# Two mixtures of experts: weight loads begun by SP, row tiles moved by ScalarE

### What is the reference?

```python
x = x + _L0_attn_ref(_layernorm(x), ...)
x = x + _L0_xattn_ref(_layernorm(x), ctx_2048, ...)
x = x + _L0_ffn_ref(_layernorm(x), ...)      # first mixture (f0)
x = x + _L1_attn_ref(_layernorm(x), ...)
x = x + _L1_xattn_ref(_layernorm(x), ctx_2048, ...)
x = x + _L1_ffn_ref(_layernorm(x), ...)      # second mixture (f1)

# f0, for each expert e
out = out + comb[:, e:e + 1] * ((silu(hs @ gate_proj[e].T) * (hs @ up_proj[e].T)) @ down_proj[e].T)
# f1, for each expert e
routed = routed + comb[:, e:e + 1] * (silu(xf @ w1[e]) @ w2[e])
```

### What does the change do?

SP begins the loads of experts 4 and up, after it has begun the loads of the first `top` row tiles (6 and 2); the first four experts' loads stay with GpSimd. The other row tiles, and all stores of results, are begun by ScalarE at the end of its step: after step n it asks for tile n + 2 and stores tile n - 1 (counted from the first routed step). SP signals what is stored after its last weight load.

```diff
-        self.s_up, self.s_down = sig("up"), sig("down")
+        early, late = (sig("up"), sig("down")), (sig("up_sp"), sig("down_sp"))
+        self.s_up, self.s_down = ([(early if w < 4 else late)[x] for w in range(len(self.experts))] for x in range(2))
...
     def sp(self, entry):
...
-        for n in range(self.first - 2, self.last + 3):
-            i = n + 2 - self.first
-            if i < self.NR:
-                if i < self.top:
-                    e.wait_ge(*self.s_sent[i].after(N))
-                if i >= self.XB:
-                    e.wait_ge(*self.s_xt.after(N, i - self.XB))
-                e.dma_start(self.xb[i % self.XB], self.k.table[i * P:i * P + P, :]).then_inc(
-                    *self.s_xin[i % self.XB].up(N, i))
-            i = n - 2 - self.first
-            if i >= 0:
-                e.wait_ge(*self.s_ev.after(N, self.first + i))
-                e.dma_start(self.k.table[i * P:i * P + P, :], self.ob[i % self.OB]).then_inc(
-                    *self.s_kept[i % self.OB].up(N, i))
-                if i:
-                    self._stored(i - 1)
-        self._stored(self.NR - 1)
+        for i in range(self.top):
+            e.wait_ge(*self.s_sent[i].after(N))
+            self._load_rows(e, i)
+        for w in range(4, len(self.experts)):
+            self._load_up(w)
+            self._load_down(w)
+        for i in range(self.NR):
+            self._stored(i)
+
+    def _load_rows(self, e, i):
+
+        if i >= self.XB:
+            e.wait_ge(*self.s_xt.after(self.name, i - self.XB))
+        e.dma_start(self.xb[i % self.XB], self.k.table[i * P:i * P + P, :]).then_inc(
+            *self.s_xin[i % self.XB].up(self.name, i))
+
+    def _act_moves(self, n):
+
+        e, N, i = self.k.act, self.name, n + 2 - self.first
+        if self.top <= i < self.NR:
+            self._load_rows(e, i)
+        i = n - 1 - self.first
+        if 0 <= i < self.NR:
+            e.wait_ge(*self.s_ev.after(N, self.first + i))
+            e.dma_start(self.k.table[i * P:i * P + P, :], self.ob[i % self.OB]).then_inc(
+                *self.s_kept[i % self.OB].up(N, i))
...
     def _load_up(self, w):
-        e, N = self.k.pool, self.name
+        e, N = self.k.pool if w < 4 else self.k.sp, self.name
...
     def _load_down(self, w):
-        e, N, x = self.k.pool, self.name, self.experts[w]
+        e, N, x = self.k.pool if w < 4 else self.k.sp, self.name, self.experts[w]
...
     def _up(self, w):
...
-        if w + 1 < len(self.experts):
+        if w < 3:
             self._load_up(w + 1)
...
     def act(self, entry):
...
             m.then_inc(*self.s_hthi.up(N, n))
+            self._act_moves(n)
+        if self.last == len(self.steps) - 1:
+            self._act_moves(self.last + 1)
```

More of the change, by code:

```diff
@@ L1411, in plan @@
         for w in range(len(self.experts)):
-            self.s_up.plan((N, w), 16)
+            self.s_up[w].plan((N, w), 16)
             for s_ in (self.s_ulo, self.s_dlo) + ((self.s_uhi, self.s_dhi) if w else ()):
                 s_.plan((N, w))
-            self.s_down.plan((N, w), 32)
+            self.s_down[w].plan((N, w), 32)
         W = len(self.experts)
@@ L1586, in _load_up @@
     def _load_up(self, w):
-        e, N = self.k.pool, self.name
+        e, N = self.k.pool if w < 4 else self.k.sp, self.name
         if w:
             e.wait_ge(*self.s_ulo.after(N, w - 1))
-        e.dma_start(self.uraw[:, :, :], self.w_up[self.experts[w]]).then_inc(*self.s_up.up(N, w))
+        e.dma_start(self.uraw[:, :, :], self.w_up[self.experts[w]]).then_inc(*self.s_up[w].up(N, w))
     def _down_low(self, w, half):
@@ L1600, in _load_down @@
         e.dma_start(self.draw[:, 0:2, :], self.w_down[x, 0:256, :].rearrange("(k p) n -> p k n", p=P)).then_inc(
-            *self.s_down.up(N, w))
-        e.dma_start(self.draw[0:96, 2, :], self.w_down[x, 256:INNER, :]).then_inc(*self.s_down.up(N, w))
+            *self.s_down[w].up(N, w))
+        e.dma_start(self.draw[0:96, 2, :], self.w_down[x, 256:INNER, :]).then_inc(*self.s_down[w].up(N, w))
     def _up(self, w):
         e, N, b = self.k.pool, self.name, self.buffer(w)
-        e.wait_ge(*self.s_up.after(N, w))
+        e.wait_ge(*self.s_up[w].after(N, w))
         e.tensor_copy(self.UH[:, b, :, :], self.uraw[:, :, :]).then_inc(*self.s_uhi.up(N, w))
@@ L1616, in _down @@
         e, N, b = self.k.pool, self.name, self.down_buffer(w)
-        e.wait_ge(*self.s_down.after(N, w))
+        e.wait_ge(*self.s_down[w].after(N, w))
         for ps, ks in self.halves():
@@ L1674, in _act_first @@
         if i < KD:
-            e.wait_ge(*self.s_up.after(N, 0))
+            e.wait_ge(*self.s_up[0].after(N, 0))
             e.activation(self.UH[:, b, i, :], self.uraw[:, i, :], ACT.Copy).then_inc(*self.s_uhi_act.up(N, i))
@@ L1679, in _act_first @@
         if KD <= i < KD + 2:
-            e.wait_ge(*self.s_down.after(N, 0))
+            e.wait_ge(*self.s_down[0].after(N, 0))
             ps, ks = self.halves()[i - KD]
```

### What does the profiler show before the change?

The page is one execution under the profiler, slowest core; times in us unless marked ns, Lnnn a source line. Parts: engine busy times, 40 slices in busy tenths (PEclk is TensorE's granted clock), DMA queues, the critical chain, the costliest instruction groups (busy, mean ns, idle before and its releaser), DMA issues.

```text
span 2058.0 us, 30774 instructions
## 1 busy us (share of the span) xinstructions
PE 1847.7 (90%) x10241; PEld 1605.0 (78%) x10241; DVE 1109.9 (54%) x2750; ACT 788.2 (38%) x2029; POOL 1001.5 (49%) x964
## 2 busy tenths in 40 slices
PE   6999899772999999889978999999999999998796
PEld 4888777562999898778857888888887888886695
DVE  5666875450333333223766666666665667545244
ACT  3766642200222222112146656656564333213231
POOL 3444331584383759784446646456453103006584
PEclk9999999986999999899979999999999999889998
DMA  3556320353363546453333333233321210003465
GB/s 104 166 153 193 133 113 1 109 192 130 114 206 118 163 160 192 153 166 111 87 96 100 98 88 91 61 95 98 80 70 43 69 47 21 1 3 118 169 213 192
DMA packets 102694, 232.33 MB, mean 113 GB/s; under 512 B 18816, under 2 KB 19072, under 8 KB 99472
## 3 DMA queue, kind: packets, MB, share of 16 engines
q1 hardware_dynamic: 82224, 144.11, 23.5%
q0 software_dynamic: 19744, 85.47, 12.6%
q10 hardware_dynamic: 576, 0.79, 0.1%
HBM read 126.23 MB, written 57.93 MB: 89 GB/s over the span
## 4 chain that ended last, share of the span: by engine, by line
PE 73%; DVE 7%; POOL 4%; another core or an unknown queue 3%; issue 3%; ACT 3%; DMA 3%; SPq 3%; ACTq 0%; DVEq 0%; POOLq 0%
PE bank L151 60%; PE bank L959 4%; PE bank L943 2%; PE bank L2044 2%; PE bank L2053 2%; SPq L622 1%; SPq L607 1%; POOL f_UL L163 1%; DMA a_g<-a_f 1%; DMA a_QL<-a_g 1%; POOL a_g L653 1%; PE bank L329 1%; POOL a_E L659 1%; PE bank L940 1%
## 5 line engine op out<-in xcount | busy, mean ns | idle before, releaser
L659 POOL TENSOR_SCALAR a_E<-a_E,a_inv 128x128 f32<-128x128 f32 (+3 forms) x384 | 220.6, 592 | 222.9 <-DVE a_inv L794 222.9
L151 PE MATMUL bank<-f_UH,f_XH 128*128 x596 | 201.6, 338 | 22.6 <-POOL f_UL L163 14.5
L692 ACT ACTIVATE a_E<-a_E,a_top 128x512 f32<-128x512 f32 (+3 forms) x384 | 211.2, 567 | 7.0 <-DVE a_top L788 6.9
L151 PE MATMUL bank<-f_UH,f_XL 128*128 x596 | 194.1, 326 | 0.0
L151 PE MATMUL bank<-f_UL,f_XH 128*128 x596 | 193.9, 325 | 0.0
L1711 DVE TENSOR_TENSOR f_gate<-bank,f_gate 128x352 f32<-128x352 f32 x79 | 41.3, 523 | 263.7 <-PE bank L151 205.7
L151 PE MATMUL bank<-a_PHL,a_VH 128*128 128x512 f32 (+3 forms) x768 | 180.8, 324 | 0.3 <-DVE a_QL L163 0.3
L684 ACT ACTIVATE a_PHL<-bank 128x512 fp32r<-128x512 f32 (+1 forms) x288 | 130.8, 528 | 131.4 <-PE bank L959 131.4
L788 DVE CUSTOM_DVE_ANT_0 a_E<-a_causal,bank 128x512 f32<-128x512 bf16 (+3 forms) x384 | 163.7, 481 | 29.6 <-PE bank L943 18.0
L1654 ACT ACTIVATE f_HH<-bank 128x256 fp32r<-128x256 f32 x220 | 60.0, 325 | 283.0 <-PE bank L2044 237.2
L151 PE MATMUL bank<-f_DH,f_HH 128*128 (+1 forms) x330 | 141.2, 428 | 27.5 <-issue 21.1
(11 more groups left out here) (397 smaller groups left out, 5066.9 us busy)
## 6 DMA issues: line engine op xcount, KB each, us to landing
f_uraw<-f_up POOLq DMA_DIRECT2D x18, 1408.0 KB, 6.6
f_xb<-table SPq DMA_DIRECT2D x86, 256.0 KB
table<-f_ob SPq DMA_DIRECT2D x86, 256.0 KB
table<-a_zeros SPq DMA_DIRECT2D x31, 512.0 KB, 4.4
f_draw<-f_down POOLq DMA_DIRECT2D x27, 512.0 KB
a_g<-a_f SPq DMA_DIRECT2D x160, 64.0 KB, 2.0
a_raw<-a_qkv SPq DMA_DIRECT2D x36, 256.0 KB, 3.5
f_uraw<-f_up POOLq DMA_DIRECT2D x9, 704.0 KB, 4.7
```

Of the source, the lines that this page charges most:

```text
L151: m = pe.matmul(out, a, b, start=first and i == 0 and j == 0, stop=last and i == n - 1 and j == 2, skip_group_check=not check)
L659: e.tensor_scalar(self.E[sl][:, a], self.E[sl][:, a], self.inv[:, sl, i:i + 1], 0.0, ALU.mult, ALU.add).then_inc(*self.s_nrm.up(N, m - 1, i))
L692: x = e.activation(E, E, ACT.Exp, scale=-1.0, bias=self.top[:, sl, i:i + 1], accum_out=self.total[:, sl, i:i + 1])
```

### How long did it take before?

| what | value |
|---|---|
| median of 3 runs | 2069.57 us |
| profiled execution | 2059.3 us, span 2058.0 us |
| PE (TensorE) busy | 1847.7 us, 90% |
| DVE (VectorE) | 1109.9 us, 54% |
| POOL (GpSimd) | 1001.5 us, 49% |
| ACT (ScalarE) | 788.2 us, 38% |
| mean granted clock of TensorE | 0.95 |
| DMA queue of GpSimd (q0, software) | 85.47 MB, 12.6% of 16 engines |
| DMA queue of SP (q1, hardware) | 144.11 MB, 23.5% |

### What was predicted before the run?

The prediction took TensorE to bound both mixtures. It summed 2069.6 + 23 (first mixture's waits) + 48 (second's) + 8 (shared DMA engines) - 2 (GpSimd's issues) = 2147 us, range 2095 to 2190.

### Faster or slower?

New time over old: 1.0262, so slower.

The kernel became slower: 2118.01 us (median of 10 runs, 2112.51 to 2134.81) against 2066.22 us (10 runs, 2060.27 to 2071.51), 51.8 us more. The ratio is 1.0262, 95% interval 1.0234 to 1.029. The profiled execution took 2112.49 us, its span is 2111.3 us, 53.3 us longer than the span before.

The account below looks back on a forecast made before the run.

Parts of the forecast that it names:

- The direction: Whole kernel: slower by over 0.2%, chance 0.85; within 0.2%, 0.10; faster by over 0.2%, 0.05.
- its starting point: The time of the kernel before the change from which the forecast's sum began: 2069.6 us.
- The moment of the request: ScalarE requests tile i at the end of step i-2, about 0.7 us after TensorE's transposes of that step.
- The landing: Row tile's load: a 256 KB load like a_raw lands in 3.5 us, a 64 KB one in 2.0.
- the term of 57 waits of 0.4 us, 23 us: First mixture: 3.1 us left before the tile is wanted, so TensorE stands about 0.4 us at each of 57 tiles.
- such meetings: Row tiles that share the DMA engines with a weight load: 8 us added, a guess from those loads' size.
- The second mixture: No gate, up about 1.9 us, 1.2 us left: TensorE stands about 2.3 us at each of 21 tiles, 48 us.
- GpSimd's issues: GpSimd no longer begins 13 and 5 experts' loads; on the path only inside a few waits, about 2 us gained.

### Why was the prediction right on the direction and too high on the size?

The main cause of the slowdown is the moment at which a row tile is requested: with one run of matmuls up left before TensorE wants it, instead of two to three steps ahead. Asked for one step earlier, with everything else of the change kept, the kernel took 2071.78 us instead of 2118.01; the old kernel with only the request made late took 2130.44 us against 2066.62.

- **The direction.** The prediction said that ScalarE asks for tile i at the end of step i-2, that TensorE does only one run of matmuls up before it wants the tile, and that it then stands still. The trace has 48.1 us of such waits where there were none, of 53.3 us between the two spans. It forecast 2147 us, 77 more than its starting point; the kernel took 2118.01, inside the range of 2095 to 2190 and 51.8 more than before. The size owes something to luck: two terms that were 43 us too high together (23 and 20, below) stood beside one that was 12 us too low and 10 us that were not in the sum.
- **The moment of the request: mis-sized.** It was put 0.7 us behind the hidden tile's transposes, after ScalarE's two copies. The DMA began 0.03 us behind the end of the transposes: at 573.89 us, when the first copy had started at 573.88 and the second had not.
- **The landing: mis-sized.** It was taken as 3.5 us from another 256 KB load of the kernel. With no weight load beside them the row tiles landed in 2.7 to 2.9 us. The Trainium skill, page "DMA: Bandwidth & Descriptors", section "Anatomy of one DMA — SWDGE (gpsimd) path", gives a fit for GpSimd's queue of 2.0 us and the bytes at 436 GB/s; an estimate by it is 2.6 us for 256 KB. The loads on the chain here, on ScalarE's queue, took 2.71 us at the least.
- **The first mixture: the term of 57 waits of 0.4 us, 23 us, failed.** 0.03 and 2.9 us are less than the 3.83 us of up, so a tile whose request and load are undisturbed does not wait at all. 20.1 us were lost all the same, in 11 waits. Nine of them, 13.0 us together, are at tiles whose load met a load of weights; 8 us had been guessed for such meetings. The longest, 6.3 us, met none: ScalarE had itself stood idle for 10.1 us before it began that load (at 916.49 us), which then landed in 2.76 us. What held ScalarE the trace puts down to an unknown queue. With the request one step earlier ScalarE stood idle as long (12.1 us) and no row tile was waited for. The 23 and 8 us of the prediction come to 31; the waits were 20.1.
- **The second mixture: right mechanism, 48 us forecast, 28.0 measured.** Every one of the 21 tiles waited, as said, but 1.3 us on average and not 2.3. The 0.03 and 2.9 us less the 1.91 us of up leave 1.0 us for an undisturbed tile; the longest wait, beside GpSimd's gathers, was 3.0.
- **Two terms were not in the sum.** Transposes that start behind a wait took 0.66 us of the chain instead of 0.44, and the granted clock in the second mixture's routed steps fell from 1.00 to 0.95. With both, TensorE's busy time in these steps rose from 100.99 to 111.22 us for the same 590 matmuls. These 10.2 us and the 28.0 us of waits are the 38.2 us by which the steps grew (101.93 to 140.17 us), and so nearly all of the 38.5 us that this mixture lost.
- **GpSimd's issues.** The loads that left GpSimd are those of 14 and 5 experts, where the prediction counted 13 and 5; its sum does not depend on it. About 2 us were expected back from the few waits in which these issues lie on the path; in the chain that is one place. There, from the first of two successive preparations of weights to the end of the second, it was 25.4 us before (833.89 to 859.30) and 23.7 us after (849.57 to 873.31): 1.7 us, and the end of the transfer took the issues' place, as forecast (the chain has the weight load from 858.41 on, 6.11 us).
- **Not foreseen: the weights' move may pay a part back.** With the row tiles late and the weights left on GpSimd's queue the kernel took 2130.87 us, with them on SP's queue 2118.01. The single runs overlap (2120.36 to 2135.98 and 2112.51 to 2134.81), so the 12.9 us are uncertain. The waits for row tiles are 61.3 and 48.1 us in the two profiles. At the tiles of the first mixture that met a load of weights they are nearly alike, 14.1 and 13.0 us. The rest of the 13.2 us lies at two other tiles of that mixture (13.1 and 7.1 us) and in the second (34.1 and 28.0). So it is not shown that a row tile suffers less beside SP's weight loads than beside GpSimd's, and the cause of the difference stays open.

### What carries over to other kernels?

When a load moves to another engine's queue, look first at where in that engine's program its issue stands, and compare the time from there to the first use with the landing time of the load, alone and beside the largest transfer that may run then. Spare buffers do not help if the issue comes late: there were three row buffers before and after, and a request one step earlier was worth 46 us. Moving work off an engine that already waits for TensorE gave 1.7 us at the one place where it lay on the path.

### What was not expected of the hardware?

ScalarE's DMA issues did not wait for its own activations ahead of them to end. In the changed kernel's timeline of ScalarE (start, us, queue or engine, operation) the two copies of the hidden tile (L1664) stand before both DMAs in the program, the load of a row tile (L1476) and the store of a result (L1487):

```profile
573.88 0.39 ACT L1664 ACTIVATE f_HH<-bank 128x256 fp32r<-128x256 f32 x1 [1.83 <-PE bank L2057]
573.89 0.33 ACTq L1476 DMA_DIRECT2D f_xb<-table  x1
574.16 0.27 ACT L1664 ACTIVATE f_HH<-bank 96x128 fp32r<-96x128 f32 x1
574.27 1.03 ACTq L1487 DMA_DIRECT2D table<-f_ob  x1
```

The load is issued 0.01 us after the first copy starts, and the store before the second copy ends.

A wait of under 2 us was followed by a lower clock of TensorE. Stretches of the changed kernel (stretch, us, busy us of PE, PEld, DVE, ACT and POOL with their instructions, granted clock, DMA share, GB/s): steps with short waits, one wait, the work behind it, and the next steps.

```profile
1970.00:1979.40 9.40, 8.07 (x46) 6.91 (x46) 2.99 (x6) 2.21 (x5) 5.96 (x4) 1.00 0.30 88
1979.44:1983.15 3.71, 1.87 (x12) 1.58 (x11) 0.97 (x3) 1.00 (x3) 3.63 (x3) 1.00 0.94 304
1983.15:1987.40 4.25, 4.25 (x14) 3.43 (x15) 0.69 (x1) 0.60 (x1) 0.07 (x1) 0.60 0.49 173
1987.50:1999.00 11.50, 9.43 (x55) 8.10 (x54) 4.00 (x8) 3.22 (x8) 5.28 (x3) 1.00 0.29 93
```

TensorE sat idle 1.84 us ahead of 1983.15. The granted clock, 1.00 until then, averages 0.60 over the next 4.25 us, a mix of the two levels, 2.4 and 1.2 GHz, and is back at 1.00 behind it. The nine matmuls down took 3.54 us there instead of 2.10. The waits of 0.9 and 1.1 us in the steps before show no such fall. The length of the wait alone does not decide it: behind idle stretches of 1.92 us (ahead of 2024.70), 1.99 us (ahead of 2031.68) and, in the first mixture, 3.52 us (ahead of 753.05) the granted clock stayed at 1.00.
